# Row-by-row tiles in five graph aggregations: every 22nd instead of every 33rd

**Trace summary.** The page is one execution under the profiler, slowest core; times in us unless marked ns, Lnnn a source line. Parts: engine busy times, 40 slices in busy tenths (PEclk is TensorE's granted clock), DMA queues, the critical chain, the costliest instruction groups (busy, mean ns, idle before and its releaser), DMA issues.

```text
span 8142.5 us, 111135 instructions
## 1 busy us (share of the span) xinstructions
PE 4008.3 (49%) x19975; PEld 2870.6 (35%) x20158; DVE 3164.9 (39%) x8280; ACT 1065.5 (13%) x2896; POOL 4632.9 (57%) x4720
## 2 busy tenths in 40 slices
PE   2344444344444344444334444568888873444445
PEld 1233333233233323333223333345555552333334
DVE  7223222222232222222422322268888885222223
ACT  1000000000000000000100000056666663000001
POOL 8655556555555555555455555546666644555553
PEclk7566566666566665656656556689999996666567
DMA  2111111111111111111111111145555541111111
GB/s 77 51 41 42 42 41 45 54 42 42 41 42 42 52 43 42 42 42 43 51 42 41 41 42 42 40 102 127 127 127 128 127 109 36 41 42 43 42 42 43
DMA packets 411204, 468.73 MB, mean 58 GB/s; under 512 B 117250, under 2 KB 318293, under 8 KB 410530
## 3 DMA queue, kind: packets, MB, share of 16 engines
q0 software_dynamic: 150464, 307.83, 13.8%
q1 hardware_dynamic: 215124, 132.51, 6.5%
q10 hardware_dynamic: 44958, 21.26, 1.0%
HBM read 435.73 MB, written 27.81 MB: 57 GB/s over the span
## 4 chain that ended last, share of the span: by engine, by line
issue 31%; ACTq 30%; PE 16%; SPq 15%; DVE 5%; another core or an unknown queue 1%; ACT 1%; DMA 0%; POOL 0%; DVEq 0%
ACTq L516 23%; SPq L516 12%; ACTq L509 4%; ACTq L580 3%; PE psum L1141 3%; PE psum L1106 3%; PE psum L1117 2%; PE psum L1099 2%; SPq L509 2%; PE psum L1028 1%; PE psum L1092 1%; PE psum L1084 1%; PE psum L1063 1%; PE psum L1129 1%
## 5 line engine op out<-in xcount | busy, mean ns | idle before, releaser
L886 POOL DMA_INDIRECT pool<-table,src_col x3800 | 3611.1, 950 | 2688.6 <-ACTq L609 1474.9
L1063 PE MATMUL psum<-pool 128*128 x8300 | 1931.7, 406 | 3439.8 <-SPq L633 1735.4
L1063 PEld LDWEIGHTS psum<-pool 128*128 128x128 f32 x8300 | 1690.6, 298 | 3930.6 <-issue 3920.2
L1845 DVE TENSOR_TENSOR work<-work,psum 128x1024 f32 x520 | 635.1, 1221 | 4411.7 <-PE psum L1069 1790.7
L1855 DVE TENSOR_SCALAR pool<-iota_f,rel_col,ew_col 128x128 f32<-128x128 f32 x3320 | 896.2, 360 | 9.9 <-ACT work L1206 5.3
L858 POOL DMA_INDIRECT gath<-table,src_col x520 | 510.9, 983 | 356.7 <-PE psum L1092 236.0
L1053 PE MATMUL psum<-zero_rows,iota_b 128*128 128x512 bf16 x1029 | 486.2, 570 | 26.1 <-DVE work L1845 22.2
L1069 PE MATMUL psum<-zero_rows,iota_b 128*128 128x512 bf16 x868 | 442.5, 590 | 33.8 <-issue 32.4
L858 POOL DMA_INDIRECT ew_col<-table,src_col x312 | 296.5, 950 | 163.8 <-PE psum L1092 83.9
L1324 ACT ACTIVATE pool<-psum 128x512 f32<-128x512 f32 (+1 forms) x104 | 55.7, 562 | 2523.6 <-issue 2440.8
L1106 PE MATMUL psum<-pool,weights 128*128 128x512 f32 x416 | 230.7, 636 | 249.6 <-issue 249.6
(11 more groups left out here) (250 smaller groups left out, 3863.6 us busy)
## 6 DMA issues: line engine op xcount, KB each, us to landing
pool<-table SPq DMA_DIRECT2D x7040, 0.5 KB
pool<-table ACTq DMA_DIRECT2D x7040, 0.5 KB
pool<-table,src_col POOLq DMA_INDIRECT x3800
pool<-edge_attr SPq DMA_DIRECT2D x832, 64.0 KB
pool<-step_masks SPq DMA_DIRECT2D x624, 48.0 KB
pool<-rel_rows SPq DMA_DIRECT2D x208, 128.0 KB
table<-work ACTq DMA_DIRECT2D x48, 256.0 KB
gath<-table,src_col POOLq DMA_INDIRECT x520
```

The costliest lines, as they stand in the source:

```text
L886: gp.indirect_dma_start(out=gath_ring[:, i % RING, :], out_offset=None, in_=source[:, :], in_offset=bass.IndirectOffsetOnAxis(ap=src_col[: ...
L1063: pe.matmul(window_sums(w)[:, bass.ds(places[s % REGS], 1), :].rearrange("p a d -> p (a d)"), hot_ring[:, s % HOT_RING, :], all_slots[:, b ...
L1845: v.tensor_tensor(into, into, window_sums(a), ALU.add).then_inc(steps.added, 1)
```

**Old kernel.**

| what | value |
|---|---|
| median of 3 runs | 8138.31 us (8135.58 to 8166.19) |
| profiled execution, its own time | 8144.27 us |
| its span | 8142.5 us |
| POOL busy | 4632.9 us, 57% |
| TensorE (PE) busy | 4008.3 us, 49% |
| DVE busy | 3164.9 us, 39% |
| ACT busy | 1065.5 us, 13% |
| DMA engines, mean | 58 GB/s |

**Reference program.**

```python
# GCN, three times; the edge list also has the nodes' own loops
h = z @ W
z = relu(segment_sum(h[src] * norm[:, None], dst) + b)
# GIN
agg = segment_sum(edge_weight[:, None] * x[src], dst)
# SAGE
msg_sum = segment_sum(x[src], dst)
```

**Change tried.**

`EVERY` goes from 33 to 22, so 34 tiles of a pass come row by row instead of 22, and 748 are gathered instead of 760. The 128 rows of a tile are now spread evenly over the batches between its queue's previous tile and itself (about 10 to 11 batches, so 12 or 13 rows a batch, where it was 16 batches of 8 rows). Addresses are still loaded 16 at a time. ScalarE's tiles are issued 9 batches ahead. The semaphores that count rows are no longer one per pass with growing targets: there is one for SyncE and two for ScalarE, and SyncE sets them to zero after each tile. The addresses lie 32 partitions further down in `plan_reg`.

```diff
--- before.py
+++ after.py
@@ -153,7 +153,7 @@
         RING = 48
         HOT_RING = 4 * WINDOW
         NBATCH = RING // BATCH
-        EVERY = 33
+        EVERY = 22
         ROW_TILES = [t for t in range(2 * EVERY - 1, NT - 1, EVERY)]
         NROW = len(ROW_TILES)
         GATHERED = [t for t in range(NT) if t not in ROW_TILES]
@@ -161,13 +161,11 @@
         TILE_BATCHES = ceil_div(NSW, BATCH)
         ROW_SLOTS = 4
         ROW_SLOT = 84
-        ROW_BASE = 32
+        ROW_BASE = 64
         ROW_MAGIC = ceil_div(1 << 16, EVERY)
-        SPAN = 2 * (EVERY - 1) // BATCH
-        ROWS_PART = P // SPAN
-        BEFORE_RELEASE = SPAN // 2
-        assert (EVERY - 1) % BATCH == 0 and ROWS_PART * SPAN == P
-        assert all((t * ROW_MAGIC) >> 16 == t // EVERY for t in range(NT + 1))
+        ROW_LOAD = 16
+        AHEAD = 9
+        assert all((t * ROW_MAGIC) >> 16 == t // EVERY for t in range(NT + 1)) and ROW_BASE + NROW <= P
         assert all(sum(u < t for u in ROW_TILES) == max(t // EVERY - 1, 0) for t in range(NT))
         assert all((t in ROW_TILES) == (max((t + 1) // EVERY - 1, 0) > max(t // EVERY - 1, 0)) for t in range(NT))
         MAGIC = ceil_div(1 << 16, RING)
@@ -488,33 +486,35 @@
             return 16 * (nth * gathered_to(NSW) + gathered_to(b * BATCH + 1))
 
         row_index_here = sem("row_index_here")
-        sync_rows = [sem(f"sync_rows{i}") for i in range(5)]
-        scalar_rows = [[sem(f"scalar_rows{i}{k}") for k in range(2)] for i in range(3)]
+        sync_rows = sem("sync_rows")
+        scalar_rows = [sem(f"scalar_rows{k}") for k in range(2)]
 
         def row_batch(j):
 
             return (ROW_TILES[j] - j) // BATCH
 
-        def rows_here(nth, j):
-
-            if j % 2 == 0:
-                return sync_rows[nth], 16 * P * (j // 2 + 1)
-            turn, k = divmod(j // 2, 2)
-            whole = sum(1 for u in range(1, NROW, 2) if u // 2 % 2 == k)
-            return scalar_rows[nth // 2][k], 16 * P * (nth % 2 * whole + turn + 1)
-
-        def fetch_rows(engine, kind, nth, j, part, source, kept):
-
-            if part % 2 == 0:
-                kept[:] = nc.values_load_multi_w_load_instructions(
-                    plan_reg[ROW_BASE + j:ROW_BASE + j + 1, part * ROWS_PART:(part + 2) * ROWS_PART], engines=[kind], min_val=0,
-                    max_val=(N - 1) * D * 4, skip_runtime_bounds_check_because="sources are numbers of nodes")[1]
+        def rows_here(j):
+
+            return sync_rows if j % 2 == 0 else scalar_rows[j // 2 % 2]
+
+        def row_window(j):
+
+            ahead = AHEAD if j % 2 else 0
+            first = row_batch(j - 2) - ahead if j >= 2 else -1
+            return first, row_batch(j) - ahead
+
+        def fetch_rows(engine, kind, j, b, source, kept):
+
+            first, end = row_window(j)
+            lo, hi = (P * (x - first) // (end - first) for x in (b, b + 1))
             flat = source.rearrange("n d -> (n d)").bitcast(U8).rearrange("(a n) -> a n", a=1)
             into = all_slots[:, ROW_SLOT + j % ROW_SLOTS, :].bitcast(U8)
-            for k in range(ROWS_PART):
-                e = part * ROWS_PART + k
-                engine.dma_start(into[e:e + 1, :], flat[:, bass.ds(kept[part % 2 * ROWS_PART + k], D * 4)]
-                                 ).then_inc(rows_here(nth, j)[0], 16)
+            for e in range(lo, hi):
+                if e % ROW_LOAD == 0:
+                    kept[:] = nc.values_load_multi_w_load_instructions(
+                        plan_reg[ROW_BASE + j:ROW_BASE + j + 1, e:e + ROW_LOAD], engines=[kind], min_val=0,
+                        max_val=(N - 1) * D * 4, skip_runtime_bounds_check_because="sources are numbers of nodes")[1]
+                engine.dma_start(into[e:e + 1, :], flat[:, bass.ds(kept[e % ROW_LOAD], D * 4)]).then_inc(rows_here(j), 16)
 
         qsrc_here = [sem(f"qsrc_here{i}") for i in range(Q_SLOTS // GROUP)]
 
@@ -599,6 +599,14 @@
             act.wait_ge(plan_t_made, ROW_INDEX_MADE)
             act.wait_ge(stored, table_stored(which))
             kept = []
+
+            def rows_after(b):
+                for u in range(1, NROW, 2):
+                    first, end = row_window(u)
+                    if first <= b < end:
+                        fetch_rows(act, mybir.EngineType.Activation, u, b, source, kept)
+
+            rows_after(-1)
             last = TILE_BATCHES - NBATCH
             for j in range(last):
                 if j % REGS == 0:
@@ -607,10 +615,7 @@
                     past = load_waits(mybir.EngineType.Activation, PLAN, first, (n - 1) * BATCH + 1, NW, BATCH)
                 act.wait_ge(steps.done, past[j % REGS])
                 act.sem_inc(slots_free, 1)
-                for u in range(1, NROW, 2):
-                    part = j - (row_batch(u) - SPAN - BEFORE_RELEASE)
-                    if 0 <= part < SPAN:
-                        fetch_rows(act, mybir.EngineType.Activation, steps.nth, u, part, source, kept)
+                rows_after(j)
 
         FIRST_POW = DC // 8
         BESIDE = NT // (NGR + 2)
@@ -625,18 +630,24 @@
 
                 sp.wait_ge(stored, table_stored(which))
                 kept = []
+
+                def rows_after(b):
+                    for j in range(0, NROW, 2):
+                        first, end = row_window(j)
+                        if b == first and j >= ROW_SLOTS:
+                            sp.wait_ge(slots_free, steps.released(row_batch(j - ROW_SLOTS)))
+                        if first <= b < end:
+                            fetch_rows(sp, mybir.EngineType.SP, j, b, source, kept)
+
+                rows_after(-1)
                 for b in range(TILE_BATCHES):
                     sp.wait_ge(batch_here[b % NBATCH], batch_value(steps.nth, b))
                     for j in range(NROW):
                         if b == row_batch(j):
-                            sp.wait_ge(*rows_here(steps.nth, j))
+                            sp.wait_ge(rows_here(j), 16 * P)
+                            sp.sem_clear(rows_here(j))
                     sp.sem_inc(landed[steps.nth], 1)
-                    for j in range(0, NROW, 2):
-                        part = b - (row_batch(j) - SPAN)
-                        if part == 0 and j >= ROW_SLOTS:
-                            sp.wait_ge(slots_free, steps.released(row_batch(j - ROW_SLOTS)))
-                        if 0 <= part < SPAN:
-                            fetch_rows(sp, mybir.EngineType.SP, steps.nth, j, part, source, kept)
+                    rows_after(b)
 
             flat_row = dst_in.rearrange("(a e) -> a e", a=1)
             sp.dma_start(first_last[:, 0, 0:NT], flat_row[:, 0:WHOLE + 1:P],
```

**After the run.** Slower: a run takes 11.1% more time than it did.

The changed kernel takes 9034.77 us (median of 9 runs, 9010.61 to 9082.14) against 8136.94 us (10 runs); the ratio is 1.1105, with an interval of 1.1081 to 1.1128. That is 898 us more. The direction was forecast, the size was not: 9580 us was predicted, and 9150 us was the lower end of the range. The profiled execution took 9015.99 us, span 9014.2 us.

What follows compares the result with a forecast made beforehand. The prediction took single-row issue on the full SyncE and ScalarE queues as the bound: 269 us rows plus 35 us loads less 15 us gathers, 289 us a pass, 1445 us in five; 8138 + 1445 gives about 9580 us, range 9150 to 10100.

Steps and rivals of the forecast that it cites:

- what bounds: In the five aggregations, POOL could gather every 1.25 us but pauses 295 us a pass, filled by single-row issue on two full queues.
- 75 us off for the 60 gathers: On POOL, 12 gathers fewer a pass at 1.25 us save 15 us, 75 us in five passes.
- fit into nothing that is free: On SyncE and ScalarE, 768 added rows each a pass find no free time, so POOL has to pause longer.
- the price of a row, 0.35 us: On both row queues, each added row costs 0.35 us, as while POOL stands still: 269 us a pass.
- the price of a load: On the row queues, 48 more loads of 16 addresses at 1.11 us, some beside gathers, add about 35 us a pass.
- the bookkeeping: Clearing of semaphores is a few instructions a tile and counts for nothing.

**Why the direction was right and the size wrong.**

A pass is one of the five aggregations. A step is a stretch of over 0.6 us from the start of one row instruction (a register move or a row DMA) to the queue's next instruction; most are about 0.7 us or twice that, where a move otherwise takes 0.03 us and a row DMA 0.23 us.

**The main cause.** The change puts 3840 more single-row DMAs on SyncE and as many on ScalarE, and these two queues, not POOL, set the pace of the aggregations. With only the number of row tiles put back to every 33rd the kernel took 8182.45 us against 9034.77 us: 852 us of the 898 us. It is the issue that costs and not the transfer: with the same 64 KB per tile in one DMA it took 7459.7 us, and with two rows in each DMA 8083.6 us. With fixed addresses, the same transfers but no register moves and no address loads, it took 8070.46 us. POOL's idle time before its gathers grew from 2688.6 to 3586.9 us. The Trainium skill, "Perfetto Trace Analysis", section "What 'DMA-bound' means", names this case: the bound can be the sequencer that issues the DMAs, whose track is then solid with them. The trace agrees: SyncE's row line takes 1202 of the 1435 us of a pass. The section also says that large descriptors are what matters then. With two rows in each DMA the packets stayed as many as in the changed kernel (222,832 and 52,638 on the two hardware queues) and only the issues were halved, and 951 us went; so what helped here was fewer issues.

**Right: what bounds.** The prediction read that POOL gathers every 1.25 us only in runs, and that its pauses are filled by SyncE and ScalarE issuing rows. The experiments bear it out. Without the gathers after the first 48 of each pass the kernel still needed 1114 us a pass for the rows, more than 748 x 1.25 = 935 us. What the prediction did not ask is which of the two queues sets the pace. Before, the chain that ended last ran 23% of the span through ScalarE's row line and 12% through SyncE's; after the change it is SyncE's with 36% and ScalarE's with 2%.

**Not borne out: 75 us off for the 60 gathers.** POOL's busy time fell by 60 us. The time of a pass is accounted for on either queue without them, so none of it is seen to come through to the end. The term is small.

**Wrong on SyncE, not on ScalarE: the rows "fit into nothing that is free".** SyncE spent 155 us a pass at its waits and counts before, and 52 us after, 103 us less. But little of it was free beside the rows. 63 us of it lie behind SyncE's last row of a pass (74 us before, 11 after): before, its last row tile was tile 725 of 782, and ScalarE went on sending rows for some 50 us longer; now it is tile 747, and SyncE ends only some 6 us after ScalarE. The other 41 us lie between its rows: waits of over 1.5 us fell from 18 to 1 us a pass, and the rest is mostly fewer 0.7 us steps at the counts. ScalarE filled nothing either: its time outside rows and address loads was 172 us a pass before and 175 us after.

**Wrong: the price of a row, 0.35 us.** This is the step that failed, and the one that fails on both queues. The prediction took 768 x 0.35 = 269 us a pass for the added rows; they took 206 us on SyncE (1202 instead of 996), 0.27 us each, and 116 us on ScalarE (1096 instead of 981), 0.15 us each. The 0.35 us came from one stretch in which POOL stood still. It is about right for such a stretch, but over a pass the steps cost more than the issue itself, and they did not grow with the rows: on SyncE they were 704 us a pass before and 694 after, on ScalarE 653 and 475, though in the latter the waits for TensorE grew from 32 to 86 us. The steps go with the gathers in progress, and behind such a step the next instructions often go through in about 0.01 us, so an added row pays less than its full price. They also depend on how POOL gathers. Counting a pause of over 0.4 us as the end of a run, it worked mostly in runs of 8 gathers before (352 of 444) and of 4 after (655 of 768); with the number of row tiles put back it was 8 again (286 of 459). With POOL made to wait for two batches at a time, 8 gathers a run, the changed kernel took 9537.29 us, close to the 9580 us predicted, and SyncE's rows took 1302 us a pass instead of 1202. So shorter runs, which the prediction did not foresee, can be most of the miss. That POOL also starts up to one batch later in that kernel was not separated from it.

**Wrong, the other way: the price of a load.** 48 more address loads a pass were put at 35 us; they took 65 us on SyncE and 56 us on ScalarE. On SyncE that is 1.35 us for each added one, in part since all of them became longer (0.94 us in the mean before, 1.09 us after, to the start of the next instruction).

**Overlooked: the bookkeeping.** The prediction set it to nothing. The new spread of the rows, ScalarE's lead (9 batches, where it was 8) and the zeroed semaphores together cost some 51 us at every 33rd tile. Which of the three does was not tried.

**The sum.** In us a pass, predicted and as either queue shows it:

| | predicted | SyncE | ScalarE |
|---|---|---|---|
| rows | +269 | +206 | +116 |
| address loads | +35 | +65 | +56 |
| gathers left out | -15 | - | - |
| everything else | 0 | -97 | +3 |
| the pass | +289 | +174 | +174 |

Five passes grew by 872 us in the profiled executions. On ScalarE the whole miss is the price of a row. On SyncE 63 us a pass of it are that price and 97 us are the time that it had spent behind its last row and at its counts; its dearer loads take 30 us of that back. The range was too narrow at its lower end: it left no room for rows that cost less than in POOL's pauses.

**What to carry to other kernels.**

Before you move work to queues that look full, add up each of them by itself over a whole pass, see which one is on the chain that ended last, and when in the pass each has its last work: the account has to close on every one of them. Price an added instruction from the total of a whole pass and not from one fast or slow stretch, and ask whether the change also alters what runs beside it; here the length of POOL's runs of gathers changed. And a tile moved from POOL's gathers to 128 row DMAs saves 1.25 us at the one place and cost 852 / 60 = 14 us at the other (12 tiles more in each of five passes): that pays only while those queues have time to spare.

**What the runs showed of the hardware.**

While POOL's indirect gathers are in progress, the sequencers of SyncE, ScalarE and TensorE go in steps of about 0.7 us, even for an instruction that moves one register (29 ns in a stretch without gathers, up to 794 ns with them). SyncE has 443 instructions of 0.64 to 0.80 us a pass in the changed kernel; with the gathers after the first 48 of each pass left out it has 38, nearly all of them beside these 48. With the rows in one DMA per tile SyncE, which then has 239 sequencer instructions a pass in place of 4710, had none, and TensorE, whose products take their slots from registers, had 383 a pass against 2. VectorE, with 213 sequencer instructions a pass, had none in either. They set in late: in the kernel before, in runs of 8 gathers and more, ScalarE's row line stood in steps for 1% of the time or less beside each of the first three gathers, 41% beside the fourth and 89 to 95% from the fifth on (SyncE 1%, 17%, 61%, then 76 to 83%). Why a gather does this to other sequencers stays open; no run here separates fetching of instructions, the registers or the descriptors.

So neither half of the load reaches its own pace beside the other: the rows with the first 48 gathers alone take 1114 us a pass, all gathers with one DMA for each row tile 1123 us, both together 1435 us.
